# Router logits folded into the output projection of an attention and mixture-of-experts layer

## The chip, the cores and the metric

One core of one Trainium2 chip runs the whole layer in one launch. The metric is the device time of a run in microseconds (us); smaller is better. The engines are TensorE (PE, its weight loads PEld), VectorE (DVE), ScalarE (ACT), GpSimd (POOL) and SyncE (SP); each runs its own list of instructions in order and waits on semaphores.

## What is computed

The reference, cut to what matters. x has 2048 rows of 256, the context 2 x 77 rows, there are 16 heads and 8 experts of 256 -> 1024 -> 256 with 384 places each.

```
x = x + tanh(g_xattn) * (sparsemax_attention(layernorm(x), ctx) @ Wo + bo)
n = layernorm(x)
logits = n @ router_w.T
chosen_e = argmax(softmax(logits)); chosen_p = max(softmax(logits))
pos = place of the row in its expert; kept = pos < 384
buf[chosen_e, pos] = n * kept
h = gelu(buf @ w1 + b1); eo = h @ w2 + b2
x = x + tanh(g_ffn) * eo[chosen_e, pos] * chosen_p * kept
```

## The kernel before, in words

The rows are held as 16 chunks of 128 (`NCH`), 8 of each batch (`CB`). The stages follow one another.

Setup and query loop. SP loads constants, weights and x; ACT's queue loads the small vectors, among them the biases of L562 to L567, whose count PE waits for (L1135). DVE normalises chunk after chunk (`normed`, L784). For each chunk PE turns it (`turn_input`, L1182), ACT copies it out of PSUM to `xnT`, and PE forms the queries (`queries`, L1191, with the weights in the array and the chunk streaming); `turn_input(c + 2)` follows `queries(c)`. Between them stand `spread` and `variances` (L1201, L1208), from which DVE makes a first guess of sparsemax's threshold (`products` L797, `guess` L802), and `halved` (L791) makes a 16-bit copy of the queries.

Attention loop (L412 to L419). PE forms scores, four Newton steps follow between PE, ACT (`relu`, L618) and DVE (`mask`, `newton`), and at the end of a chunk the output is turned (L1300), copied by ACT (L622) and multiplied by Wo (`project`, L1306) into a PSUM bank, from which DVE adds it to x (`added`, L908) and measures the row statistics (`measured`, L914). A flag tells whether Newton has converged; a general loop stands behind it and is not entered.

Second norm and logits. DVE aggregates the statistics (`norm_scales`, L725), ACT takes the root (L671), DVE inverts it (L1013). Then a loop goes over the 16 chunks: `norm` (L1019) writes the normalised rows, ACT copies them to x for the dispatch (L675), PE turns them (L1443), ACT copies them to `xnT` (L677), PE multiplies them with the router's weights (L1450), DVE copies 8 logits (L1024):

```
for s in range(B):
    norm(0, s)
with dve.Fori(0, CB - 1) as i:
    for s in range(B):
        norm(i + 1, s)
        logits(i, s)
```

Meanwhile POOL makes the high 16-bit parts of the weights of experts 0 and 1 (`weights_high`, L528): 16 quarters, four of w1 and four of w2 for each expert. It begins at the first normalised chunk (L531).

Routing. DVE takes maximum, one-hot and places (L1039 to L1064); PE sums the places (L1465 to L1468). POOL waits for the indices (L538) and issues 16 indirect DMAs, one per chunk, that write the rows to their experts (L540). SP then loads the rows of the first two experts (L457).

Experts. PE turns the rows (L1478), DVE splits them into two 16-bit parts (`split_rows`, L1077 and L1080). `weights_low` (L1070) is the DVE counterpart of `weights_high`: it waits for each quarter of POOL's. PE's order for an expert is `up(0)`, then `up(f)`, `down(f - 1)` for each f; the first `down` waits for all 8 quarters of `weights_low` (`s_wl`, L1496) and for `hl` (L1086) of its block. SP loads expert e + 2's w1 behind the same 8 quarters (L475). For experts 2 to 7 POOL's quarters run in the expert loop (L542 to L545). At the end rows are gathered and added to x.

Of the kernel before, what the change touches and what calls it, by code (L numbers as in the profile page):

```python
# [7 lines left out]
ALU = mybir.AluOpType  # L8
# [7 lines left out]
P = 128  # L16
# [43 lines left out]
C_ONE = C_TRI + P  # L60
C_HEAD = C_ONE + P
# [51 lines left out]
def flamingo_layer(nc, x_d, ctx_d, gx_d, gf_d, wq_d, bq_d, wk_d, bk_d, wv_d, bv_d, wo_d, bo_d,  # L113
                   rw_d, w1_d, b1_d, w2_d, b2_d, cst_d, sel_d, neg_d, out_d):
    with ExitStack() as ctx:
# [53 lines left out]
        x = sb("x", [P, NCH, D])  # L169
        x1 = sb("x1", [P, NCH, D])  # L170
# [86 lines left out]
        mh = msk[:].bitcast(FP16)  # L257
        shift = xh[:].rearrange("p s k c -> p (s k c)")[:, 0:2 * B * D].bitcast(F32).rearrange("p (s d) -> p s d", s=B)
# [9 lines left out]
        var_bank = S[1][0:2 * Q, 2 * 512:3 * 512]  # L268
        X = [psum(f"X{s}", [P, 512]) for s in range(B)]
# [49 lines left out]
        s_n2 = sems("s_n2")  # L319
        s_n2p = sems("s_n2p")  # L320
        s_n2t = sems("s_n2t")
        s_n2c = sems("s_n2c")
        s_lgp = sems("s_lgp")
        s_lgc = sems("s_lgc")
# [107 lines left out]
        def _(sp):  # L432
# [55 lines left out]
        def _(gp):  # L488
# [65 lines left out]
        def _(act):  # L554

            for s in range(B):
                act.sem_inc(s_qc[s], 1)
                act.sem_inc(s_n2p[s], 1)
# [45 lines left out]

            turned_input(0)
# [90 lines left out]
        def _(dve):  # L696

            for s in range(B):
                dve.sem_inc(s_lgc[s], 1)
# [140 lines left out]

            links = [Link(dve, q) for q in fast.link]
# [710 lines left out]
```

## Time and profile before

| | us |
|---|---|
| median of 3 runs | 540.45 |
| lowest, highest run | 535.48, 544.28 |
| the profiled execution | 535.87 |
| its span, first to last instruction | 534.0 |
| PE busy in it | 376.0 (70%) |
| DVE busy | 343.0 (64%) |
| ACT busy | 215.7 (40%) |
| POOL busy | 162.2 (30%) |
| mean granted clock of TensorE, share of full | 0.883 |

Times in the rows are us from the span's start; L12 is line 12 of the kernel before. PEclk is the granted clock as a share of 2.4 GHz; 0.50 is 1.2 GHz. A row of the chain of waits gives start, length and what the end of the program waited for at that time. A timeline row gives a run of like instructions with their count, and in brackets how long the engine had been idle and who ended that.

### The profile page before, as it was taken

To read this page: it belongs to the slowest core of one execution; us is meant where nothing else is said; L and a number is where in the kernel's file an instruction comes from. 1 tells how busy PE (TensorE), PEld (TensorE's weight loads), DVE (VectorE), ACT (ScalarE), POOL (GpSimd) and SP (SyncE) were. 2 spreads that over 40 slices of the span, in tenths; PEclk is the share of its full clock that TensorE was granted. 3 is DMA by queue.
4 is the path that set the end of the run, shared out by engine and by line. 5 is a ranking of instruction groups with operands and counts; after the bars stand their busy time and mean duration, and the time that the engine had idled before them with its cause. 6 is when DMAs were issued, how large, how long until landed. Compare 5 with 4: busy or idle time off the path is not lost.

```text
span 534.0 us, 11737 instructions
## 1 busy us (share of the span) xinstructions
PE 376.0 (70%) x4338; PEld 292.4 (55%) x4338; DVE 343.0 (64%) x830; ACT 215.7 (40%) x400; POOL 162.2 (30%) x192
## 2 busy tenths in 40 slices
PE   2888788888878878888547600798788779779500
PEld 2587577676766666766336600465556546556300
DVE  6876457666666777677647540288798797885222
ACT  1255455555555555555224500243434334334200
POOL 5098000000000000000039165008447555570073
PEclk9979989999999999999855555699999999999855
DMA  8970000000000000000000012406336246120045
GB/s 240 377 276 1 0 2 4 1 0 0 0 0 0 0 0 0 0 0 0 1 2 0 2 69 93 162 2 227 106 120 225 73 154 193 58 94 29 31 138 177
DMA packets 26220, 38.13 MB, mean 71 GB/s; under 512 B 1779, under 2 KB 22618, under 8 KB 25943
## 3 DMA queue, kind: packets, MB, share of 16 engines
q1 hardware_dynamic: 23792, 32.87, 18.5%
q0 software_dynamic: 1536, 4.20, 2.4%
q10 hardware_dynamic: 871, 0.78, 0.6%
q8 instruction: 14, 0.23, 0.2%
q14 instruction: 7, 0.06, 0.0%
HBM read 27.35 MB, written 10.49 MB: 71 GB/s over the span
## 4 chain that ended last, share of the span: by engine, by line
PE 45%; DVE 30%; issue 15%; POOL 3%; DMA 3%; ACT 2%; DVEq 1%; ACTq 1%; POOLq 0%
PE S L1123 13%; PE S L1501 8%; PE S L1489 7%; PE X L1123 6%; DVE qT L1086 4%; DVE VB L1070 4%; DVE rlo L854 4%; PE X L1306 3%; DVE hT L871 3%; POOL qT L550 3%; PE S L1191 2%; DVE xn L1019 2%; PE S L1450 1%; DVE x L908 1%; DMA b1r<-b_dram 1%
## 5 line engine op out<-in xcount | busy, mean ns | idle before, releaser
L618 ACT ACTIVATE r<-S 128x768 f16<-128x768 f32 (+1 forms) x160 | 107.2, 703 | 90.6 <-PE S L1123 90.6
L1501 PE MATMUL S<-r,qT 128*128 128x256 f16 x384 | 74.2, 275 | 26.1 <-DVE qT L1086 25.9
L687 ACT ACTIVATE qT<-S,b1e 128x384 f16<-128x384 f32 x64 | 37.2, 581 | 127.8 <-PE S L1489 127.8
L1086 DVE TENSOR_TENSOR qT<-hT,qT 128x384 f16<-128x384 f32 x64 | 53.2, 832 | 39.4 <-ACT hT L689 39.2
L1123 PE MATMUL S<-partsT,nega 128*128 128x128 bf16 x640 | 53.4, 222 | 18.3 <-DVE partsT L884 14.8
L528 POOL TENSOR_TENSOR KB<-w,scale 128x512 f16<-128x512 f32 x32 | 43.6, 1392 | 73.7 <-PE S L1501 64.2
L519 POOL TENSOR_TENSOR rest<-delta 128x16 f32<-128x16 f32 x16 | 3.4, 215 | 203.1 <-DVE delta L895 203.1
L1501 PEld LDWEIGHTS S<-r,qT 128*128 128x128 f16 x384 | 37.6, 98 | 43.9 <-DVE qT L1086 32.9
L1123 PEld LDWEIGHTS S<-partsT,nega 128*128 128x128 bf16 x640 | 38.9, 98 | 30.7 <-DVE partsT L884 17.5
L1501 PE MATMUL S<-w2l,qT 128*128 128x256 f16 x192 | 52.6, 274 | 0.0
L528 POOL TENSOR_TENSOR r<-w,scale 128x512 f16<-128x512 f32 x32 | 49.0, 1561 | 11.0 <-DMA w<-w_dram 11.0
L1123 PE MATMUL S<-qT,KB 128*128 (+1 forms) x320 | 48.0, 291 | 0.8 <-issue 0.8
L1489 PE MATMUL S<-xh,KB 128*128 128x384 f16 x128 | 42.5, 332 | 2.1 <-issue 2.1
L848 DVE TENSOR_SCALAR msk<-r 128x512 f16<-128x512 f16 (+1 forms) x128 | 37.4, 318 | 8.0 <-ACT r L618 5.3
L1489 PE MATMUL S<-xl,KB 128*128 128x384 f16 x128 | 42.5, 332 | 0.0
L1489 PE MATMUL S<-xh,VB 128*128 128x384 f16 x128 | 42.5, 332 | 0.0
L1123 PEld LDWEIGHTS S<-qT,KB 128*128 128x128 f32 x320 | 41.1, 199 | 0.9 <-issue 0.9
L1123 PE MATMUL X<-r,indq 128*32 128x128 f16 x640 | 31.3, 222 | 11.7 <-DVE x L908 8.9
L1070 DVE SCALAR_TENSOR_TENSOR VB<-w,KB 128x512 f16<-128x512 f32 x32 | 37.1, 1186 | 0.0
L689 ACT ACTIVATE hT<-S,b1e 128x384 f32<-128x384 f32 x64 | 36.7, 574 | 0.0
L908 DVE SCALAR_TENSOR_TENSOR x<-X,tg,x 128x256 f32 (+1 forms) x16 | 7.7, 484 | 42.7 <-PE X L1306 42.7
L1123 PEld LDWEIGHTS X<-r,indq 128*32 128x32 f16 x640 | 19.4, 95 | 21.9 <-issue 13.1
(180 smaller groups left out, 709.5 us busy)
## 6 DMA issues: line engine op xcount, KB each, us to landing
w<-w_dram SPq DMA_DIRECT2D x16, 1024.0 KB, 8.6
dispatch_rows<-x SPq DMA_DIRECT2D x2, 1536.0 KB, 16.0
bufr<-dispatch_rows SPq DMA_DIRECT2D x8, 384.0 KB, 6.7
expert_rows<-eo SPq DMA_DIRECT2D x8, 384.0 KB, 3.0
x<-x_dram SPq DMA_DIRECT2D x4, 512.0 KB, 10.9
out_dram<-x SPq DMA_DIRECT2D x4, 512.0 KB, 3.4
b2b<-b_dram SPq DMA_DIRECT2D x8, 128.0 KB, 7.4
cst<-cst_dram SPq DMA_DIRECT2D x1, 352.5 KB, 2.8
```

What stands on the lines that cost most here:

```text
L528: nc.gpsimd.tensor_tensor(high[:, s, q], full[:, s, q], scale[:], ALU.mult).then_inc(s_wh, 1)
L550: gp.indirect_dma_start(out=yg[:, c, :], out_offset=None, in_=eo_d, in_offset=bass.IndirectOffsetOnAxis(ap=srci[:, c:c + 1], axis=0)).then ...
L618: nc.scalar.activation(rh[:, s, a * P:b * P], S[s][:, a * P:b * P], ACT.Relu).then_inc(fast.relu[s], 1)
L687: nc.scalar.activation(hh[:, f, :], bank, ACT.Gelu, bias=b1e[:, s, f:f + 1], scale=1 / WS)
L689: nc.scalar.activation(hT[:, f % 2, :], bank, ACT.Gelu, bias=b1e[:, s, f:f + 1], scale=1 / WS).then_inc(s_ge, 1)
L848: nc.vector.tensor_scalar(mh[:, s, cols], rh[:, s, cols], 0.0, FLOOR if k <= PASSES else 0.0, ALU.is_gt, ALU.max).then_inc(fast.mask[s], 1)
L854: nc.vector.scalar_tensor_tensor(rlo[:, s, cols], S[s][:, cols], 0.0, rh[:, s, cols], ALU.max, ALU.subtract).then_inc(fast.low[s], 1)
L1070: nc.vector.scalar_tensor_tensor(part[:, s, q], full[:, s, q], WS, high[:, s, q], ALU.mult, ALU.subtract).then_inc(s_wl, 1)
L1086: nc.vector.tensor_tensor(hl[:, f, :], hT[:, f % 2, :], hh[:, f, :], ALU.subtract).then_inc(s_hl, 1)
L1123: return mm(out, lhsT, rhs, start=first, stop=True, skip_group_check=True)
L1489: last = mm(S[0][:, (f % 2) * 512:(f % 2) * 512 + CAP], w1_part(w, s, k, f), r[:, s, k, :], start=n == 0, stop=n == len(products) - 1)
L1501: last = mm(S[1][:, 512 * t:512 * t + D], h[:, f, t * P:(t + 1) * P], w2_part(w, s, f), start=f == 0 and n == 0, stop=f == FT - 1 and n == 2)
```

## The change

The logit of a row is rs * (x1 . r - mean * sum(r)), with r a row of the router's weights and x1 = x + bo' + tanh(g) * (o @ Wo). So Wo times the router's weights becomes 8 more columns of Wo (`woe`, 264 wide), x times the router's weights is formed in the query loop (from the normalised chunks, scaled back by sd), and both are added in `added`, so that 8 more columns of x1 hold x1 . r. Behind the attention loop only the mean and the scale are applied, on all 16 chunks at once; the loop over chunks goes. ACT writes the normalised rows for the dispatch. x and x1 get rows of 264. POOL makes only w1 of expert 0 before the dispatch, and w2 of expert 0 and all of expert 1 behind it; DVE's w2 quarters of expert 0 move behind `split_rows`, and the gate's arithmetic moves behind the w1 quarters. One DMA more loads bo as rows. The general loop gets the same 264 columns.

```
@@ -58,6 +58,7 @@
+XW = D + E
@@ -142,9 +143,10 @@
-        wo = sb("wo", [P, DH, D])
+        woe = sb("wo", [P, DH, XW])
+        wo = woe[:, :, 0:D]
...
-        bcol = sb("bcol", [P, 4])
+        bcol = sb("bcol", [P, 6])
@@ -166,8 +168,12 @@
-        x = sb("x", [P, NCH, D])
-        x1 = sb("x1", [P, NCH, D])
+        xe = sb("x", [P, NCH, XW])
+        x1e = sb("x1", [P, NCH, XW])
+        x, x1 = xe[:, :, 0:D], x1e[:, :, 0:D]
+        of_rows = sb("of_rows", [P, DH + 2, E])
+        router_wo, router_sum, router_bo = of_rows[:, 0:DH, :], of_rows[:, DH, :], of_rows[:, DH + 1, :]
+        minus = sb("minus", [P, NCH])
@@ -255,6 +261,8 @@
+        woT = oT[:].rearrange("p s g t -> p (s g t)")
+        bo_cols = xl[:].rearrange("p s k c -> p (s k c)")[:, 0:2 * D].bitcast(F32).rearrange("p (k m) -> p k m", k=DH)
@@ -266,6 +274,7 @@
+        router_bank = S[0][:, 0:(NCH + DH + 2) * E]
@@ -443,8 +455,8 @@
             for k in range(2):
-                sp.dma_start(buf_d[k * half:(k + 1) * half, :].rearrange("(p r) d -> p (r d)", p=P),
-                             x1[:, 0:half // P, :].rearrange("p c d -> p (c d)")).then_inc(s_zero, 16)
+                sp.dma_start(buf_d[k * half:(k + 1) * half, :].rearrange("(p r) d -> p r d", p=P),
+                             x1[:, 0:half // P, :]).then_inc(s_zero, 16)
@@ -521,24 +533,26 @@
-            def weights_high(s, loads):
+            def weights_high(s, loads, layers=(0, 1)):
...
+                    if j // 4 not in layers:
+                        continue
...
-            gp.wait_ge(s_n2[0], 1)
-            for s in range(2):
-                weights_high(s, 16)
+            gp.wait_ge(s_after, 1)
+            weights_high(0, 16, (0,))
...
-            for s in range(B):
-                gp.wait_ge(s_n2p[s], CB + 1)
...
+                gp.wait_ge(s_rows, c + 1)
...
+            weights_high(0, 16, (1,))
+            weights_high(1, 16)
@@ -555,12 +569,12 @@
+                             (rows[4:6, :], bo_d.rearrange("(g p) -> g p", p=P)),
@@ -602,6 +616,8 @@
+            act.wait_ge(s_woT, 1)
+            nc.scalar.copy(woT, X[1][:, :]).then_inc(s_woc, 1)
@@ -669,14 +685,11 @@
             nc.scalar.activation(sd[:], mv[:, :, 1], ACT.Sqrt, bias=eps[:, 0:1]).then_inc(s_sd, 1)
-            with act.Fori(0, CB) as i:
-                for s in range(B):
-                    act.wait_ge(s_n2[s], i + 1)
-                    nc.scalar.copy(x[:, bass.ds(i + CB * s, 1), :], xn[:, s:s + 1, :]).then_inc(s_n2p[s], 1)
-                    act.wait_ge(s_n2t[s], i + 2)
-                    nc.scalar.copy(xnT[:, s].rearrange("p k t -> p (k t)"), X[s][:, 0:D]).then_inc(s_n2c[s], 1)
+            act.wait_ge(s_minus, 1)
+            for c in range(NCH):
+                nc.scalar.activation(x[:, c, :], x1[:, c, :], ACT.Identity, bias=minus[:, c:c + 1], scale=rs[:, c:c + 1]).then_inc(s_rows, 1)
...
-            nc.scalar.activation(t3[:].rearrange("p c e -> p (c e)"), t3[:].rearrange("p c e -> p (c e)"), ACT.Exp).then_inc(s_ex, 1)
+            nc.scalar.activation(lg[:].rearrange("p c e -> p (c e)"), lg[:].rearrange("p c e -> p (c e)"), ACT.Exp).then_inc(s_ex, 1)
@@ -734,10 +746,13 @@
             dve.wait_ge(s_smT, 1)
-            nc.vector.tensor_copy(bcol[:], X[0][:, 0:4])
+            nc.vector.tensor_copy(bcol[:], X[0][:, 0:6])
...
+            for k in range(DH):
+                ins = nc.vector.tensor_scalar(bo_cols[:, k, :], cst[:, C_ONE:C_ONE + P], bcol[:, 2 * DH + k:2 * DH + k + 1], None, ALU.mult)
+            ins.then_inc(s_cols, 1)
@@ -838,6 +853,24 @@
+            wide = lambda ap: ap.unsqueeze(2).to_broadcast([P, NCH, E])
+            row = lambda ap: ap.unsqueeze(1).to_broadcast([P, NCH, E])
+            each = lambda c: row(cst[:, c:c + E])
+            dve.wait_ge(s_lx, 1)
+            nc.vector.tensor_tensor(t3[:], router_bank[:, 0:NCH * E].rearrange("p (c e) -> p c e", e=E), wide(sd[:]), ALU.mult)
+            nc.vector.tensor_copy(of_rows[:].rearrange("p k e -> p (k e)"), router_bank[:, NCH * E:]).then_inc(s_lr, 1)
...
+            def logits_of_input():
...
+                dve.wait_ge(s_lr, 1)
+                nc.vector.tensor_copy(woe[:, :, D:XW], router_wo).then_inc(s_rt, 1)
+                nc.vector.tensor_tensor(oh[:], wide(mv[:, :, 0]), row(router_sum), ALU.mult).then_inc(s_rt, 1)
+                dve.wait_ge(s_rt, 2)
+                nc.vector.tensor_tensor(t3[:], t3[:], oh[:], ALU.add).then_inc(s_rt, 1)
+                dve.wait_ge(s_rt, 3)
+                nc.vector.scalar_tensor_tensor(xe[:, :, D:XW], row(router_bo), tg[:, 0:1], t3[:], ALU.mult, ALU.add).then_inc(s_rt, 1)
+                dve.wait_ge(s_rt, 4)
@@ -905,8 +938,8 @@
                 dve.wait_ge(s_xb, i + CB * s + 1)
-                nc.vector.scalar_tensor_tensor(x1[:, bass.ds(c, 1), :], X[s][:, OUT_AT:OUT_AT + D].unsqueeze(1), tg[:, 0:1],
-                                               x[:, bass.ds(c, 1), :], ALU.mult, ALU.add).then_inc(fast.x1[s], 1)
+                nc.vector.scalar_tensor_tensor(x1e[:, bass.ds(c, 1), :], X[s][:, OUT_AT:OUT_AT + XW].unsqueeze(1), tg[:, 0:1],
+                                               xe[:, bass.ds(c, 1), :], ALU.mult, ALU.add).then_inc(fast.x1[s], 1)
@@ -936,6 +969,7 @@
                     guess(3)
+                    logits_of_input()
@@ -1009,45 +1043,24 @@
             norm_scales()
+            dve.wait_ge(s_var, 2)
+            nc.vector.tensor_tensor(oh[:], wide(mv[:, :, 0]), row(router_sum), ALU.mult).then_inc(s_after, 1)
+            dve.wait_ge(s_after, 1)
+            link(nc.vector.tensor_tensor(t3[:], x1e[:, :, D:XW], oh[:], ALU.subtract))
...
-            def norm(i, s):
...
-            def logits(i, s):
...
+            nc.vector.scalar_tensor_tensor(minus[:], mv[:, :, 0], -1.0, rs[:], ALU.mult, ALU.mult).then_inc(s_minus, 1)
+            link(nc.vector.tensor_tensor(lg[:], t3[:], wide(rs[:]), ALU.mult))
...
-            nc.vector.tensor_tensor(t3[:], lg[:], wide(lmax[:]), ALU.subtract).then_inc(s_sh, 1)
-            link(nc.vector.tensor_tensor(oh[:], lg[:], wide(lmax[:]), ALU.is_equal))
+            nc.vector.tensor_tensor(oh[:], lg[:], wide(lmax[:]), ALU.is_equal)
+            link(nc.vector.tensor_tensor(lg[:], lg[:], wide(lmax[:]), ALU.subtract))
+            dve.sem_inc(s_sh, 1)
...
-            dve.wait_ge(s_ex, 1)
-            link(nc.vector.tensor_reduce(out=t2[:], in_=t3[:], axis=AX_X, op=ALU.add))
-            link(nc.vector.reciprocal(gate[:], t2[:]))
-            link(nc.vector.tensor_scalar(gate[:], gate[:], tg[:, 1:2], None, ALU.mult))
@@ -1099,9 +1111,16 @@
             nc.vector.tensor_copy(b1e[:, 0, :], b1T[:, 0:FT]).then_inc(s_b1e, 1)
-            for j in range(NQ):
+            for j in range(NQ // 2):
...
+            dve.wait_ge(s_ex, 1)
+            link(nc.vector.tensor_reduce(out=t2[:], in_=lg[:], axis=AX_X, op=ALU.add))
+            link(nc.vector.reciprocal(gate[:], t2[:]))
+            link(nc.vector.tensor_scalar(gate[:], gate[:], tg[:, 1:2], None, ALU.mult))
+            nc.vector.tensor_tensor(gate[:], gate[:], kept[:], ALU.mult)
...
+            for j in range(NQ // 2, NQ):
+                weights_low(0, 0, j)
@@ -1132,8 +1150,8 @@
             last.then_inc(s_cxT, 1)
-            pe.wait_ge(s_small, 16 * 5)
-            nc.tensor.transpose(X[0][:, 0:4], rows[0:4, :], ident[0:4, 0:4])
+            pe.wait_ge(s_small, 16 * 6)
+            nc.tensor.transpose(X[0][:, 0:6], rows[0:6, :], ident[0:6, 0:6])
@@ -1208,13 +1226,34 @@
+            def logits_of(c):
...
+                for k in range(DH):
+                    last = mm(router_bank[:, c * E:(c + 1) * E], xnT[:, c % 2, k, :], rwT[:, k, :], start=k == 0, stop=k == DH - 1)
+                return last
...
+            for g in range(DH):
+                for k in range(DH):
+                    last = nc.tensor.transpose(X[1][:, (g * DH + k) * P:(g * DH + k + 1) * P], wo[:, g, k * P:(k + 1) * P], ident)
+            last.then_inc(s_woT, 1)
...
+            pe.wait_ge(s_woc, 1)
...
+            pe.wait_ge(s_cols, 1)
+            at = lambda n: router_bank[:, (NCH + n) * E:(NCH + n + 1) * E]
+            by_router = [[woT[:, (g * DH + k) * P:(g * DH + k + 1) * P] for k in range(DH)] for g in range(DH)]
+            by_router += [[cst[:, C_ONE:C_ONE + P]] * DH, [bo_cols[:, k, :] for k in range(DH)]]
+            for n, sides in enumerate(by_router):
+                for k in range(DH):
+                    mm(at(n), sides[k], rwT[:, k, :], start=k == 0, stop=k == DH - 1)
...
+                last = logits_of(c)
+                if c == NCH - 1:
+                    last.then_inc(s_lx, 1)
@@ -1225,6 +1264,7 @@
                 pe.wait_ge(s_qc[u], CB + 1)
+            pe.wait_ge(s_lr, 1)
@@ -1303,7 +1343,7 @@
                 for g in range(DH):
-                    last = mm(X[s][:, OUT_AT:OUT_AT + D], oT[:, s, g, :], wo[:, g, :], start=g == 0, stop=g == DH - 1)
+                    last = mm(X[s][:, OUT_AT:OUT_AT + XW], oT[:, s, g, :], woe[:, g, :], start=g == 0, stop=g == DH - 1)
@@ -1365,6 +1405,7 @@
                 pe.wait_ge(s_vx, NT)
+                pe.wait_ge(s_rt, 1)
@@ -1437,31 +1478,7 @@
-            def turn_normed(i, s):
...
-            def logits(i, s):
...
```

## Rows read from the trace of the kernel before

**Rows 1.** Chain of waits, end of attention to first expert: start us, us, what.
```profile
273.50 1.18 DVE mv L725 x16
...
287.24 1.51 DVE xn L1019
...
308.42 0.19 DVE srci L1064
...
335.32 1.51 PE X L1478 x6
```
**Rows 2.** Busy by stretch: length, PE, PEld, DVE, ACT, POOL, PEclk, DMA, GB/s.
```profile
28.70:32.00 3.30, 3.28 (x15) 3.30 (x16) 2.21 (x6) 1.24 (x4) 3.06 (x16) 0.50 1.05 366
32.00:36.00 4.00, 4.00 (x32) 4.00 (x31) 2.96 (x5) 2.31 (x9) 3.76 (x13) 0.82 1.04 363
...
44.00:48.00 4.00, 2.96 (x23) 2.43 (x22) 3.18 (x6) 2.00 (x7) 3.65 (x5) 1.00 0.00 0
...
277.00:303.00 26.00, 20.74 (x92) 18.68 (x92) 16.33 (x31) 12.44 (x31) 19.15 (x16) 0.50 0.00 0
```
**Rows 3.** Timeline of POOL: start us, us, engine, line, op, out<-in, count [idle before].
```profile
275.88 5.10 POOL L528 TENSOR_TENSOR KB<-w,scale 128x512 f16<-128x512 f32 x4 [9.50 <-issue]
...
309.56 1.37 POOL L540 DMA_INDIRECT dispatch_rows<-x,dsti  x1 [13.41 <-DVE srci L1064]
...
329.79 0.96 POOL L540 DMA_INDIRECT dispatch_rows<-x,dsti  x1 [0.30 <-issue]
...
366.60 6.31 POOL L528 TENSOR_TENSOR r<-w,scale 128x512 f16<-128x512 f32 x4 [1.71 <-DMA w<-w_dram]
```
**Rows 4.** Timeline of DVE, start of attention and routing.
```profile
56.55 0.69 DVE L791 CAST w2l<-qT 128x1024 f16<-128x1024 f32 x1 [0.44 <-ACT qT L596]
...
303.24 0.28 DVE L1041 TENSOR_TENSOR oh<-lg,lmax 128x128 f32<-128x128 f32 x1
303.56 0.29 DVE L1042 TENSOR_TENSOR oh<-oh,cst 128x128 f32<-128x128 f32 x1
...
304.53 0.23 DVE L1045 CAST ohb<-oh 128x128 bf16<-128x128 f32 x1
...
306.19 0.29 DVE L1055 TENSOR_TENSOR t<-X,oh 128x128 f32<-128x128 f32 x1
...
308.58 2.49 DVE L1070 SCALAR_TENSOR_TENSOR VB<-w,KB 128x512 f16<-128x512 f32 x4
...
337.81 1.01 DVE L1080 TENSOR_TENSOR xl<-X,xh 128x384 f16<-128x384 f32 x2
```
**Rows 5.** Timeline of DVE in the expert loop, while POOL works.
```profile
359.52 1.47 DVE L1086 TENSOR_TENSOR qT<-hT,qT 128x384 f16<-128x384 f32 x1
...
366.81 3.44 DVE L1070 SCALAR_TENSOR_TENSOR VB<-w,KB 128x512 f16<-128x512 f32 x2
```
**Rows 6.** Chain of waits, query loop, start of attention, logits loop.
```profile
31.19 1.71 PE S L1191 x8
...
34.54 0.89 PE S L1191 x8
...
56.54 3.08 PE S L1123 x30
...
285.71 0.67 PE S L1450 x4
```
**Rows 7.** Timeline of PE, query loop and start of the first expert.
```profile
40.26 0.44 PE L1182 MATMUL X<-cst,xn 128*128 128x128 f32 x2 [1.06 <-DVE xn L784]
...
342.74 0.40 PE L1501 MATMUL S<-r,qT 128*128 128x256 f16 x1
...
344.12 0.27 PE L1501 MATMUL S<-w2l,qT 128*128 128x256 f16 x1
```
**Rows 8.** Timeline of ACT and its DMA queue.
```profile
2.27 0.28 ACTq L567 DMA_DIRECT2D rows<-bk_dram  x1
...
275.87 0.41 ACT L675 COPY x<-xn 128x256 f32 x1 [0.87 <-DVE xn L1019]
```

More of the change, by code:

```diff
@@ L318, in flamingo_layer @@
         s_qc = sems("s_qc")
[L319 to L324, printed above, removed]
+        s_cols = sem("s_cols")
+        s_woT = sem("s_woT")
+        s_woc = sem("s_woc")
+        s_lx = sem("s_lx")
+        s_lr = sem("s_lr")
+        s_rt = sem("s_rt")
+        s_minus = sem("s_minus")
+        s_rows = sem("s_rows")
+        s_after = sem("s_after")
         s_ohb = sem("s_ohb")
@@ L991, in attend @@
                         dve.wait_ge(q.y, B * i + s + 1)
[L992 to L993 removed]
+                        nc.vector.scalar_tensor_tensor(x1e[:, bass.ds(c, 1), :], S[s][:, 1024:1024 + XW].unsqueeze(1), tg[:, 0:1],
+                                                       xe[:, bass.ds(c, 1), :], ALU.mult, ALU.add).then_inc(q.x1, 1)
                     for s in range(B):
@@ L1011, in _ @@
             norm_scales()
+            dve.wait_ge(s_var, 2)
+            nc.vector.tensor_tensor(oh[:], wide(mv[:, :, 0]), row(router_sum), ALU.mult).then_inc(s_after, 1)
+            dve.wait_ge(s_after, 1)
+            link(nc.vector.tensor_tensor(t3[:], x1e[:, :, D:XW], oh[:], ALU.subtract))
             dve.wait_ge(s_sd, 2)
             link(nc.vector.reciprocal(rs[:], sd[:]))
-            def norm(i, s):
-                c = i + CB * s
-                dve.wait_ge(s_n2t[s], i + 1)
-                dve.wait_ge(s_n2p[s], i + 1)
-                nc.vector.tensor_scalar(xn[:, s:s + 1, :], x1[:, bass.ds(c, 1), :], mv[:, bass.ds(c, 1), 0:1].squeeze(2),
-                                        rs[:, bass.ds(c, 1)], ALU.subtract, ALU.mult).then_inc(s_n2[s], 1)
-            def logits(i, s):
-                dve.wait_ge(s_lgp[s], i + 1)
-                nc.vector.tensor_copy(lg[:, bass.ds(i + CB * s, 1), :], S[s][:, 0:E].unsqueeze(1)).then_inc(s_lgc[s], 1)
-            for s in range(B):
-                norm(0, s)
-            with dve.Fori(0, CB - 1) as i:
-                for s in range(B):
-                    norm(i + 1, s)
-                    logits(i, s)
-            for s in range(B):
-                logits(CB - 1, s)
-            for s in range(B):
-                dve.wait_ge(s_lgc[s], CB + 1)
-            wide = lambda ap: ap.unsqueeze(2).to_broadcast([P, NCH, E])
-            each = lambda c: cst[:, c:c + E].unsqueeze(1).to_broadcast([P, NCH, E])
+            nc.vector.scalar_tensor_tensor(minus[:], mv[:, :, 0], -1.0, rs[:], ALU.mult, ALU.mult).then_inc(s_minus, 1)
+            link(nc.vector.tensor_tensor(lg[:], t3[:], wide(rs[:]), ALU.mult))
             link(nc.vector.tensor_reduce(out=lmax[:], in_=lg[:], axis=AX_X, op=ALU.max))
-            nc.vector.tensor_tensor(t3[:], lg[:], wide(lmax[:]), ALU.subtract).then_inc(s_sh, 1)
-            link(nc.vector.tensor_tensor(oh[:], lg[:], wide(lmax[:]), ALU.is_equal))
+            nc.vector.tensor_tensor(oh[:], lg[:], wide(lmax[:]), ALU.is_equal)
+            link(nc.vector.tensor_tensor(lg[:], lg[:], wide(lmax[:]), ALU.subtract))
+            dve.sem_inc(s_sh, 1)
             link(nc.vector.tensor_tensor(oh[:], oh[:], each(C_REV), ALU.mult))
@@ L1057, in _ @@
             link(nc.vector.tensor_scalar(kept[:], pos[:], float(CAP), None, ALU.is_lt))
-            link(nc.vector.tensor_tensor(gate[:], gate[:], kept[:], ALU.mult))
             link(nc.vector.tensor_tensor(dstf[:], base[:], pos[:], ALU.add))
@@ L1126, in _ @@
                 pe.sem_inc(s_xt[s], 1)
-                pe.sem_inc(s_n2t[s], 1)
             pe.wait_ge(s_cst, 16)
@@ L1430, in attend @@
                         for g in range(DH):
-                            last = mm(S[s][:, 1024:1024 + D], oT[:, s, g, :], wo[:, g, :], start=g == 0, stop=g == DH - 1)
+                            last = mm(S[s][:, 1024:1024 + XW], oT[:, s, g, :], woe[:, g, :], start=g == 0, stop=g == DH - 1)
                         last.then_inc(q.y, 1)
@@ L1438, in _ @@
                 attend(general)
-            def turn_normed(i, s):
-                pe.wait_ge(s_n2[s], i + 1)
-                for k in range(DH):
-                    last = nc.tensor.transpose(X[s][:, k * P:(k + 1) * P], xn[:, s, k * P:(k + 1) * P], ident)
-                last.then_inc(s_n2t[s], 1)
-            def logits(i, s):
-                pe.wait_ge(s_n2c[s], i + 1)
-                pe.wait_ge(s_lgc[s], i + 1)
-                for k in range(DH):
-                    last = mm(S[s][:, 0:E], xnT[:, s, k, :], rwT[:, k, :], start=k == 0, stop=k == DH - 1)
-                last.then_inc(s_lgp[s], 1)
-            for s in range(B):
-                turn_normed(0, s)
-            with pe.Fori(0, CB - 1) as i:
-                for s in range(B):
-                    logits(i, s)
-                    turn_normed(i + 1, s)
-            for s in range(B):
-                logits(CB - 1, s)
             pe.wait_ge(s_ohb, 1)
-            for s in range(B):
-                pe.wait_ge(s_lgc[s], CB + 1)
             acc(X[0][:, 0:NCH * E], trib[:], ohb[:].rearrange("p c e -> p (c e)"), True)
```

4 lines of the change are left out of this document (removed).

## The prediction

> **What bounds the kernel now.** I read the stages off the busy slices of the page and then the chain of waits, from the end of the attention loop on. The row statistics end at 273.50 + 1.18 = 274.68 and the last index is ready at 308.61 [rows 1]; the first indirect DMA of the dispatch begins at 309.56 [rows 3]. Between them lie 34.9 us, most of them the loop of second norm and logits. The reader should see there that DVE's `norm` takes 1.51 us on the chain [rows 1], 16 times in turn with PE's 0.67 us of logits [rows 6], and that PE stays at 0.50 of its clock through 277 to 303 although its records fill 20.74 of 26 us [rows 2]. Next I read the timeline of POOL: it works from 275.88 in quarters of 5.10 / 4 = 1.27 us [rows 3], and I take a `norm` to be so long because it waits for a quarter's end. From the dispatch on everything is one chain: 16 indirect DMAs from 309.56 to 330.75 [rows 3], the load, the turn at 335.32 [rows 1], the split until 338.82 [rows 4], the experts. So this stage is worth what it lasts, and what is added in front of the attention loop, or between the dispatch and the first expert's second product, is paid in full, unless its engine waits there.
>
> **The logits loop goes (gain 23.3 us).** After the statistics DVE has twelve steps up to the one-hot in bf16: mean times sum, subtract, reciprocal, minus, scale, maximum, equal, subtract, times order, maximum, equal, cast. A linked step on 128x128 starts 0.32 after the one before (303.24 to 303.56), the cast lasts 0.23 [rows 4]; nine at 0.32, two on 128x16 at some 0.2 (0.19 for the last index [rows 1]) and the cast make 3.5 us. From the cast's end to the place sums' arrival 306.19 - 304.76 = 1.4 us passed [rows 4], of which I take 1.3, since part of it was DVE's own work; base (two steps) hides in it. From there to the last index 308.61 - 306.19 = 2.4 [rows 1, 4], less one gate step of 0.2. Index to dispatch: 0.95 [rows 1, 3]. Sum 8.0 us in place of 34.9: 27.0 less, if nothing disturbs.
>
> POOL disturbs. Its four w1 quarters now start with the first of the twelve steps and last four times about 1.3 us. While POOL runs quarters, a DVE step with two SBUF inputs waits for the quarter's end: 1.47 us for a step at 359.52, 3.44 for two at 366.81 [rows 5], against 2.49 for four when POOL was idle [rows 4]. Subtract comes before the first quarter; minus, scale, equal and subtract each wait out one, so the twelve steps reach the fourth quarter's end, about 6.0 us after the statistics, with four steps (1.2 us) to go: 7.2 instead of 3.5. Cost 3.7, gain 23.3. Bounds: 27.0 if small steps slip between quarters, 22.5 if one more step is caught. The Trainium skill (SBUF — State Buffer, Who interferes with whom) says that the port pair shared by VectorE and GpSimd is an exclusive lock, taken by a two-input VectorE op against a GpSimd op that reads SBUF, and not by a reduction. By it all four two-input steps wait and the two maxima don't, and the stage comes to the same 23.3; no routing step ran beside POOL in this trace, so the rows alone show it only for wide steps.
>
> ACT's 16 normalised rows at 0.41 each [rows 8] take 6.6 us from minus on, and POOL uses them one per 1.27 us, more than 7 us later: hidden. Without that cover 6.6 us would stand in front of the dispatch.
>
> **The query loop pays (8.9 us).** PE is most of the chain from 28.7 to 56, but for gaps like 1.06 us at 40.26 [rows 7]. The four transposes of Wo fall into its wait before the first chunk: nothing. The router's products are 8 matmuls, 16 records; four records with 8 columns took 0.67 us at 1.2 GHz [rows 6], so 2.7 us before the first `queries`, where the clock is 0.50 [rows 2]. Each chunk adds four records: 0.67 at 1.2 GHz, 0.335 at 2.4 (an estimate by halving, as the queries go from 1.71 to 0.89 [rows 6]). In the two chunks before the clock rises, near 33.4 (0.50, then 0.82 of the stretch [rows 2]), 2.7 + 1.3 = 4.0 us of work is added. If the clock rises at the same time, work then pending runs at double speed and the delay is 1.9; if it rises as much later as the router's products last, 3.6. I take 2.7. Chunks 2 to 5 add 4 x 0.335 = 1.3. Chunks 6, 10 and 14 lie in gaps where PE waits for DVE and add 0.2 in all; chunks 7 to 9 add 0.7 after a gap of 0.3; 11 to 13 add 1.0. Sum 5.9. The scores began at 56.54 [rows 6] as soon as ACT had the last queries; they now also wait for `s_lr`, behind DVE's cast of 0.69 [rows 4], the scaling (0.3) and a copy (0.2): 1.1 more. The scores, and all of ACT and DVE behind them, queue there. `logits_of_input` stands in DVE's order before a mask that PE waits for: three linked steps at 0.32 and a copy, 1.0 us. 264 instead of 256 columns are 3% of 16 projections and additions: 0.5. One DMA more in front of the last small load: 0.3 (an issue took 0.28 [rows 8]). Sum 5.9 + 1.1 + 1.0 + 0.5 + 0.3 = 8.8, with rounding 8.9. Bounds: 6.0 (four records as short as 0.22, the clock unmoved) and 13.9 (0.67 in every chunk, the router's 2.7 in full).
>
> **The first expert pays (5.9 us).** The twelve quarters that POOL made during the logits loop now start when the dispatch has been issued; in the old times that is 330.75. The four w2 quarters of expert 0 are done at 336.1, then expert 1's eight follow, at up to 6.31 / 4 = 1.6 us each beside DVE [rows 3], until some 348. DVE's split reads PSUM and ends at 338.82 as before [rows 4]. Then it makes its four w2 quarters beside POOL at 3.44 / 2 = 1.7 us each [rows 5] instead of 0.62 [rows 4]: done at 345.6, not 341.4. `hl` follows at 1.47 [rows 5]: 347.1. The first `down` began at 342.74 [rows 7]; it waits 4.4 us. ACT's GELU of f = 2, the next `up` and SP's load of expert 2's w1 queue behind (that load has until POOL needs it, after expert 0). PE's clock had risen by 344.12, its record falling from 0.40 to 0.27 [rows 7]; that took from 338.82, 5.3 us, and after the stall it starts at 1.2 GHz again. I put 3 us more at half speed: 1.5 us. Bounds: 0 (DVE's w2 done at 341.4, uncontended) and 8 (POOL holds DVE through two more steps, clock later). Nothing later absorbs it: PE is at work all through expert 0. DVE's quarters of w1 now end before the dispatch's second DMA or so; a gain of at most 0.4, left out.
>
> **Sum.** 23.3 - 8.9 - 5.9 = 8.5 us less. The profiled execution took 535.87, so it would take 527.4; the median of the runs shown, 540.45, lies 4.6 higher, so 532.0 as a median of runs. About 2% (10.8 us) is what a measurement of this kernel can tell from no change; this forecast is 1.6%.
>
> **Rivals.**
> 1. POOL costs the routing nothing. For it: steps of 0.3 us are shorter than the pauses between quarters may be; against it: wide steps that last 0.62 alone [rows 4] took 1.72 each beside POOL [rows 5], and the pauses cannot be seen. Gain 27.0 - 8.9 - 5.9 = 12.2: 528.3.
> 2. The first expert is covered: DVE's w2 quarters are done before `hl`. For it: POOL's w2 quarters are done at 336.1, before DVE asks; against it: POOL goes on with expert 1 and DVE's 3.44 for two [rows 5]. Gain 23.3 - 8.9 = 14.4: 526.1; with rival 1 as well 522.4.
> 3. Slower: PE is granted 1.2 GHz in the query loop, as it was in the loop that made the logits. For it: 277 to 303 at 0.50 with PE's records at 80% [rows 2]. Against it: 44 to 48 at 1.00 with 74% [rows 2], and the queries stay. Price: from chunk 2 on some 23 us of PE work at full clock takes twice as long, less 2 us of gaps: 21. 21 - 8.5 = 12.5 slower: 553. It turns the sign once more than some six of the fourteen chunks run at the low clock.
>
> **Chances.** Forecast 0.60, rival 1 0.15, rival 2 (with or without 1) 0.15, rival 3 0.10. The bounds of the three terms give from 27.0 - 6.0 = 21.0 less to 22.5 - 13.9 - 8 = 0.6 less: 519.5 to 539.9 on the median's base; the forecast alone 526 to 537. I give 519 to 541, with rival 3's full price left out. Over 2% faster is a quarter of the forecast's own spread, two thirds of rival 1 and nearly all of rival 2: 0.38. Slower by over 2% is the far half of rival 3 and a little more: 0.07. Within 2%: 0.55.
>
> **What would show it.** Dispatch's first DMA 10 to 12 us after the statistics, and minus, scale, equal and subtract at about 1.3 us each beside POOL's four quarters: the gain. Statistics ending 7 to 11 us later than 274.68, records of the new products at 0.08 us apart with PEclk 1.00 from 36 us on: the loss in front. The first `down` some 8 us, not 4, after the first `up`, and DVE's w2 steps at 1.7 us: the loss at the experts. The prediction is wrong if the routing takes 8 us, if the first `down` starts as early as before, or if PEclk is 0.50 in the query loop.

## The result and the profile after

The changed kernel takes 533.93 us (median of 20 runs, 526.84 to 539.90) where the kernel before takes 540.91 (20 runs): a ratio of 0.9844, 95% interval 0.9811 to 0.9877. That is 7.0 us less, where 8.5 were forecast; 533.93 lies within the range, 1.9 above the forecast of 532.0, and within 2% of the time before. The ratios here and below leave out runs more than 1.5% above the fastest of the same kernel; of the changed kernels only the combined one (f3) has such runs, three of seven, the profiled one among them.

The profiled execution took 533.99, span 532.1. It must not be set against the profiled execution of before as it stands, since the first row statistics begin to be aggregated at 28.07 us here and at 24.19 there, and this is not the change's doing alone: another execution of the kernel before (g4 below, 538.75 us) has the late setup too. So the stages are read against that one; times are us from the span's start.

| | before (g4) | after | difference |
|---|---|---|---|
| first statistics aggregated | 28.12 | 28.07 | -0.05 |
| first `queries` | 32.65 | 35.66 | +3.01 |
| scores begin | 59.78 | 68.70 | +8.92 |
| statistics end | 277.87 | 290.52 | +12.65 |
| first dispatch DMA | 312.69 | 301.64 | -11.05 |
| first `up` | 342.07 | 330.29 | -11.78 |
| first `down` | 345.89 | 339.63 | -6.26 |
| span's end | 536.9 | 532.1 | -4.8 |

By stages: the front loses 12.65, the routing gains 23.7 (34.82 becomes 11.12), dispatch and load gain 0.73, the experts lose 6.98 (194.83 becomes 201.81).

The timeline of VectorE after the change, routing and first expert (start, length, engine, line, operation, out<-in, count, in brackets the idle time before and who ended it):

```profile
289.35 1.17 DVE L737 BATCH_NORM_AGGREGATE mv<-stats 128x2 f32<-128x6 f32 x16 [1.56 <-issue]
290.55 0.29 DVE L1047 TENSOR_TENSOR oh<-mv,of_rows 128x128 f32<-128x128 f32 x1
...
291.50 0.83 DVE L1052 SCALAR_TENSOR_TENSOR minus<-mv,rs 128x16 f32<-128x16 f32 x1
292.25 0.28 DVE L1053 TENSOR_TENSOR lg<-t,rs 128x128 f32<-128x128 f32 x1
292.56 0.28 DVE L1055 TENSOR_REDUCE lmax<-lg 128x16 f32<-128x128 f32 x1
292.88 0.92 DVE L1056 TENSOR_TENSOR oh<-lg,lmax 128x128 f32<-128x128 f32 x1
293.72 1.35 DVE L1057 TENSOR_TENSOR lg<-lg,lmax 128x128 f32<-128x128 f32 x1
295.22 1.13 DVE L1059 TENSOR_TENSOR oh<-oh,cst 128x128 f32<-128x128 f32 x1
...
297.03 0.23 DVE L1062 CAST ohb<-oh 128x128 bf16<-128x128 f32 x1
...
330.11 8.99 DVE L1082 SCALAR_TENSOR_TENSOR w2l<-w,r 128x512 f16<-128x512 f32 x4
339.03 1.01 DVE L1098 TENSOR_TENSOR qT<-hT,qT 128x384 f16<-128x384 f32 x2
```

The timeline of GpSimd after the change, same stretch:

```profile
290.99 5.22 POOL L542 TENSOR_TENSOR KB<-w,scale 128x512 f16<-128x512 f32 x4 [8.79 <-issue]
301.64 1.42 POOL L552 DMA_INDIRECT dispatch_rows<-x,dsti  x1 [5.44 <-issue]
...
326.94 4.92 POOL L542 TENSOR_TENSOR KB<-w,scale 128x512 f16<-128x512 f32 x4
331.83 4.92 POOL L542 TENSOR_TENSOR r<-w,scale 128x512 f16<-128x512 f32 x4
```

The reader should lay the two over each other. The sixteen `norm` steps are gone (0.40 to 1.51 us each in the trace of before, 1.18 in the median); the twelve steps that stand in their place run from 290.55 to 297.26, 6.7 us. Four of them, with two inputs in SBUF, last 0.83 to 1.35 where they last 0.17 to 0.29 undisturbed, and each ends about when one of the four quarters from 290.99 on ends; the maximum between them takes its 0.28. At the experts the four w2 steps take 8.99 in all, in the trace's view of that tile 0.677, 0.678 (median) and 7.191 at most: one step waits until GpSimd's whole stretch is over at 331.83 + 4.92 = 336.75, the other three then take their usual 0.68. ScalarE's sixteen normalised rows (292.36 to 300.33) lie beside all this and are done before the dispatch at 301.64 asks for the first.

The timeline of TensorE after the change, query loop, scores and first expert:

```profile
35.66 2.05 PE L1209 MATMUL S<-xnT,wq 128*128 128x128 f32 x8
37.50 0.86 PE L1232 MATMUL S<-rwT,xnT 128*128 128x8 f32 x4
...
41.56 1.28 PE L1209 MATMUL S<-xnT,wq 128*128 128x128 f32 x8
42.67 0.51 PE L1232 MATMUL S<-rwT,xnT 128*128 128x8 f32 x4
...
68.70 2.34 PE L1142 MATMUL S<-qT,KB 128*128 128x128 f32 x12 [1.66 <-DVE of_rows L861]
...
339.63 0.40 PE L1518 MATMUL S<-r,qT 128*128 128x256 f16 x1 [5.34 <-DVE qT L1098]
```

and its chain of waits in the front (start, length, what):

```profile
32.59 3.21 PE S L1251 x16
...
37.71 0.65 PE S L1232 x4
...
42.83 0.35 PE S L1232 x4
...
68.70 4.71 PE S L1142 x30
```

Sixteen records of the router's products stand before the first `queries` for 3.21 us; each chunk then carries four more, 0.65 at 1.2 GHz and 0.35 at 2.4. The scores wait 1.66 us for `of_rows` and last 4.71 where they lasted 3.08 [rows 6]. The first `down` begins 9.34 after the first `up`, where it was 3.82 in g4, after a stall of 5.34.

### The profile page after: what moved, and what is told of

The parts are those of the page before. It is cut to its first block, busy times and chain, and to the rows that moved or that the text cites. A ratio compares the mean times of both kernels' runs of the same rounds, so it can differ in the third digit from the quotient of the medians.

```text
span 532.1 us, 11502 instructions
## 1 busy us (share of the span) xinstructions
PE 374.4 (70%) x4326; PEld 291.5 (55%) x4326; DVE 337.9 (64%) x810; ACT 213.4 (40%) x385; POOL 159.1 (30%) x192
## 4 chain that ended last, share of the span: by engine, by line
PE 47%; DVE 29%; issue 15%; POOL 3%; DMA 2%; ACT 2%; DVEq 1%; ACTq 1%; POOLq 0%
PE S L1142 14%; PE S L1518 8%; PE S L1506 7%; PE X L1142 6%; DVE qT L1098 5%; DVE VB L1082 4%; DVE rlo L887 4%; PE X L1346 3%; PE S L1209 3%; DVE hT L904 3%; POOL qT L564 3%; DVE x L941 1%; DMA b1r<-b_dram 1%; PE X L1200 1%; DVE xh L1089 1%
## 5 line engine op out<-in xcount | busy, mean ns | idle before, releaser
L1142 PE MATMUL S<-partsT,nega 128*128 128x128 bf16 x640 | 54.7, 225 | 18.4 <-DVE partsT L917 14.8
L542 POOL TENSOR_TENSOR r<-w,scale 128x512 f16<-128x512 f32 x32 | 47.2, 1504 | 12.0 <-DMA w<-w_dram 12.0
L941 DVE SCALAR_TENSOR_TENSOR x<-X,tg,x 128x264 f32 (+1 forms) x16 | 7.9, 493 | 44.3 <-PE X L1346 44.3
```

What stands on the lines that cost most here:

```text
L1142: return mm(out, lhsT, rhs, start=first, stop=True, skip_group_check=True)
```

## The experiments

Each edit is made to the changed kernel. The theory to be tried: GpSimd's quarters hold up VectorE and cost time in the routing and at the first expert, and the products on TensorE cost what the front loses. Its rivals stand in the expectations. "Rest" is the time from the first `up` to the span's end: 194.83 in g4, 201.81 in the changed kernel. It differs between executions of like expert stages: 194.83 to 195.97 in the three of the kernel before, 201.0 to 204.8 in after, g3, e2 and e4.

**e1: GpSimd's quarters of expert 1 wait until the first expert is under way.**

```diff
             weights_high(0, 16, (1,))
+            gp.wait_ge(s_hl, 4)
             weights_high(1, 16)
```

> The changed kernel, but POOL waits until DVE has made the first two hl blocks of expert 0 before it makes expert 1's eight quarters. Theory A (the first expert is late because DVE's four w2 quarters wait for POOL's expert-1 quarters): DVE's four w2 steps last some 2.5 us in all instead of 8.99, the first down starts about 4 us behind the first up instead of 9.3, PE's clock rises some 5 us behind the first up, and the run is 5 to 6.5 us shorter than the changed kernel. Theory B (the w2 quarters are late because they were moved behind the dispatch at all, whoever works beside them): the first down stays at 8 us or more, and the time does not move by more than 1 us.

533.84 us, ratio 0.9889 (0.9808 to 0.9970), no less than the changed kernel. The first `down` is back at 3.81 after the first `up`, yet the rest takes 203.14. The timeline of VectorE in e1 shows where the time went:

```profile
343.00 1.62 DVE L1099 TENSOR_TENSOR qT<-hT,qT 128x384 f16<-128x384 f32 x1
344.54 3.42 DVE L1083 SCALAR_TENSOR_TENSOR VB<-w,KB 128x512 f16<-128x512 f32 x2
347.89 1.61 DVE L1099 TENSOR_TENSOR qT<-hT,qT 128x384 f16<-128x384 f32 x1
```

and the timeline of TensorE in e1:

```profile
349.55 0.28 PE L1519 MATMUL S<-r,qT 128*128 128x256 f16 x1 [2.74 <-DVE qT L1099]
```

The eight quarters of expert 1 meet VectorE's steps a few blocks later, at 1.6 to 1.7 us each, and TensorE waits there. Taking the stall away moved the loss; it did not remove it. So the first `down` came as theory A has it and the time did not, and theory B fails by the first `down`.

**e2: the w1 quarters of expert 0 start after the one-hot instead of after the statistics** (one execution, 531.88 us).

```diff
-            gp.wait_ge(s_after, 1)
+            gp.wait_ge(s_ohb, 1)
             weights_high(0, 16, (0,))
```

> The changed kernel, but POOL's four w1 quarters wait for the one-hot (the last of the twelve steps) instead of the first step. Theory A (two-input DVE steps wait for POOL's quarters): from the first step to the cast's end 3.5 us instead of 6.7, no step over 0.35 us; the index chain behind it then has its two-input steps slowed by up to 2 us, and the first dispatch DMA comes about 10 us after the statistics, up to 1.5 us earlier than the 11.1 of the changed kernel. Theory B (the slow steps wait for ACT's reads of x1 or for semaphores): the steps stay at 0.8 to 1.35 us.

The timeline of VectorE in e2:

```profile
287.03 0.17 DVE L1052 SCALAR_TENSOR_TENSOR minus<-mv,rs 128x16 f32<-128x16 f32 x1
...
291.52 0.75 DVE L1070 TENSOR_SCALAR kept<-pos 128x16 f32<-128x16 f32 x1
292.30 1.19 DVE L1071 TENSOR_TENSOR dstf<-base,pos 128x16 f32<-128x16 f32 x1
293.53 1.19 DVE L1072 TENSOR_SCALAR dstf<-dstf,cst 128x16 f32<-128x16 f32 x1
```

`minus` is back at 0.17 and the twelve steps take 3.5 us, but the quarters, now from 289.74 on, catch three steps of the places. Two of these, L1070 and L1072, are TENSOR_SCALAR steps with one tensor input (0.17 and 0.23 us undisturbed), as are the `norm` steps of before, 0.41 us once GpSimd's quarters there have ended and up to 1.51 during them: not only steps with two tensor inputs are held up. From the statistics to the dispatch it takes 10.48 in place of 11.12. Again the cost moves with the quarters. The time of this one execution says nothing of the edit, since its first statistics come at 23.60.

**e3: no products in front.** It leaves out the input's share of the logits: the products on TensorE, the turned Wo and the scaling; constants send each chunk's rows to one expert. The 264 columns and VectorE's other steps stay.

```diff
-            for n, sides in enumerate(by_router):
-                for k in range(DH):
-                    mm(at(n), sides[k], rwT[:, k, :], start=k == 0, stop=k == DH - 1)
...
-                last = logits_of(c)
...
-            nc.vector.tensor_tensor(t3[:], router_bank[:, 0:NCH * E].rearrange("p (c e) -> p c e", e=E), wide(sd[:]), ALU.mult)
+            nc.vector.memset(of_rows[:], 0.0).then_inc(s_lr, 1)
```

> The changed kernel without the transposes of Wo, the router's products and the chunks' products in the query loop; the input's share of the logits is left out and replaced by constants that send each chunk to one expert. Theory A (the products are PE time on the chain, and the scores wait for the scaling behind the last one): the first scores start 7 to 9 us earlier than the 68.7 of the changed kernel if the clock behaves alike in the setup, and the run is 7 to 10 us shorter. Theory B (most of the loss in front is the clock in the setup, and not the products): the first scores start 3 to 4 us earlier and the run is under 5 us shorter.

524.38 us, 0.9708 (0.9628 to 0.9789). With the first statistics at 28.47, the scores begin at 60.35 and the statistics end at 278.46: 0.57 and 0.59 later than in g4, of which 0.35 is the start. So 12 of the 12.65 us in front hang on the products and their scaling; the 264 columns, the additional DMA and the steps of `logits_of_input`, which are all still there, leave nothing that this execution shows. The run gains 9.6 and not 12, as the rest takes 203.87 here, 2.1 more than in the changed kernel, with the rows sent to other experts.

**e4: the scaling and the copy before `halved(3)`'s cast.**

```diff
-            halved(3)
             dve.wait_ge(s_lx, 1)
             nc.vector.tensor_tensor(t3[:], router_bank[:, 0:NCH * E].rearrange("p (c e) -> p c e", e=E), wide(sd[:]), ALU.mult)
...
+            halved(3)
```

> The changed kernel, but DVE scales the products and copies the router's rows ahead of its last cast of the queries instead of behind it. Theory A (the scores wait for these two steps, queued behind the cast): the first scores start when ACT has the last queries, some 1.2 us earlier, PE idles about 0.9 us there instead of 1.66, and the run is 1 to 3 us shorter, the more if PE's clock no longer falls there. Theory B (that wait is covered by the rest of the first half): no change within 0.5 us.

531.68 us, 0.9881 (0.9789 to 0.9972): 2.2 us below the changed kernel, which its four runs (529.43 to 534.90) do not set clear of it. The gap before the scores falls from 1.66 to 0.68 us and the scores run at full clock, in the timeline of TensorE in e4 and, for comparison, in that of another execution of the changed kernel (g3):

```profile
67.42 1.58 PE L1142 MATMUL S<-qT,KB 128*128 128x128 f32 x12 [0.68 <-DVE of_rows L860]
```

```profile
70.42 1.57 PE L1142 MATMUL S<-qT,KB 128*128 128x128 f32 x12 [1.67 <-DVE of_rows L861]
```

The wait of 1.0 us is shown. That it also sets the clock is not: g3 has the longer gap and twelve records in 1.57 all the same. With a gap of 1.66 or 1.67 the twelve records take 2.34 to 2.90 in four executions (after, e1, f1, f2) and 1.57 to 1.58 in two (g3, e2); with 0.68 they take 1.58 in all four (e4, f3, g1, g2).

**f1 and f2: ScalarE makes the high quarters.** In f1, whose edit is shown, all sixteen; in f2 all but the four of w1 of expert 0, which stay with GpSimd and after which ScalarE begins.

```diff
-            gp.wait_ge(s_after, 1)
-            weights_high(0, 16, (0,))
...
-            weights_high(0, 16, (1,))
-            weights_high(1, 16)
...
+            for s in range(2):
+                for j, (full, high, _, q) in enumerate(QUARTERS):
+                    if j % 4 == 0:
+                        act.wait_ge((s_w1 if j == 0 else s_w2)[s], 16)
+                    nc.scalar.activation(high[:, s, q], full[:, s, q], ACT.Identity, scale=WS).then_inc(s_wh, 1)
             nc.scalar.activation(warm_up[:], eps[:], ACT.Gelu)
```

> ScalarE makes all sixteen high quarters of experts 0 and 1, GpSimd none. Theory A (VectorE loses its time to GpSimd's quarters, in the twelve steps and in the first expert): from the statistics' end to the first dispatch 7.9 us where the changed kernel has 11.1 (twelve steps 3.5), first down 3.8 us after the first up where it has 9.3, from the first up to the end about 195 where it has 201.8; in all some 9 to 10 us less than the changed kernel. Theory B (the quarters' time is given back elsewhere, as it was when only their start was put off): the twelve steps 3.5, but from the first up to the end 200 or more, and no more than 4 us less than the changed kernel.

> GpSimd keeps the four w1 quarters of expert 0; ScalarE makes the other twelve. Theory A: routing as in the changed kernel (11.1 us from statistics to the first dispatch), first down 3.8 us after the first up, from the first up to the end about 195: 6 to 7 us less than the changed kernel, and 3.2 more than with all sixteen on ScalarE. Theory B: from the first up to the end still 200 or more, the time within 1 us of the changed kernel's.

f1 takes 524.52 us, 0.9706 (0.9665 to 0.9748); f2 takes 527.58, 0.9756 (0.9691 to 0.9821). From the statistics to the dispatch 8.04 (f1) and 11.12 (f2), from the first `up` to the first `down` 3.82 in both, the rest 194.07 and 193.89. The timeline of VectorE in f1, with the rows that answer to those of after:

```profile
291.03 0.17 DVE L1053 SCALAR_TENSOR_TENSOR minus<-mv,rs 128x16 f32<-128x16 f32 x1
...
291.76 0.29 DVE L1057 TENSOR_TENSOR oh<-lg,lmax 128x128 f32<-128x128 f32 x1
291.97 0.28 DVE L1058 TENSOR_TENSOR lg<-lg,lmax 128x128 f32<-128x128 f32 x1
...
326.95 2.49 DVE L1083 SCALAR_TENSOR_TENSOR w2l<-w,r 128x512 f16<-128x512 f32 x4
```

and the timeline of ScalarE in f1:

```profile
300.73 2.17 ACT L694 ACTIVATE KB<-w 128x512 f16<-128x512 f32 x4
```

Theory A of these two holds at both places, and its rival, that the time is given back elsewhere, falls: f1 is 9.4 us below the changed kernel, and f2, which cures the experts alone, 6.4. Both prices can be read off: 3.1 us in the routing, some 7 to 8 at the experts.

**f3: f1, with the scaling ahead of the cast as in e4 and the router's products spread over the query loop.**

```diff
                 last = logits_of(c)
+                for n, sides in enumerate(by_router):
+                    if c == (6, 6, 10, 14)[n]:
+                        for k in range(DH):
+                            mm(at(n), sides[k], rwT[:, k, :], start=k == 0, stop=k == DH - 1)
```

> All sixteen quarters on ScalarE, the scaling and the copy ahead of the fourth half's threshold, and the four groups of router products put behind chunks 6, 6, 10 and 14 of the query loop. If the front's loss is made of the products ahead of the first query (3.2 us) and the wait at the scores (1.3): the first query 4.5 us after the first statistics where the changed kernel has 7.6, the scores some 4 us earlier, and 3 to 6 us less than with ScalarE's quarters alone, 516 to 520. Rival: the low clock of TensorE follows the setup and eats the room, so that the products cost the same wherever they stand: within 1 us of ScalarE's quarters alone.

516.56 us as the median of all seven runs; the ratio, 0.9518 (0.9469 to 0.9566), is that of the four lowest, 513.39 to 516.56. It is the best kernel here, 17.4 us below the changed one and 24 below the one before. It gains 8 us on f1, within the 516 to 520 that was expected but more than the 3 to 6 that was put for it. The two edits that it adds to f1 are not told apart. In its profiled execution (522.92, the highest of its seven) the first `queries` begin 4.69 after the first statistics where it was 7.59, but the scores at 66.92, only 1.2 before f1's. That left open what the other 6.8 us are, hence the executions that follow.

**g1 to g4 and b1: the same kernels again, with a profile.** No edit: g1 and g2 are f3, g3 is the changed kernel, b1 and g4 are the kernel before.

> The kernel before, once more, with a profile. If the late first statistics (28 us in the changed kernel, 24.2 in the profile of before) are a matter of the clock in the setup that changes from run to run, they can end at either 24 or 28 here; if the change makes them late, at 24.

> The combined kernel once more, with a profile. Its seven runs lay in two groups, 513.4 to 516.6 and 521.5 to 522.9, and the profile was taken of the highest. If the clock of TensorE in the setup makes the groups: a run of the low group has its first statistics at about 24 us (27.9 in the profile of the high one) and its scores some 4 us earlier; a run of the high group at 28 again. If the groups are made elsewhere: the first statistics at 28 in a run of the low group.

> As the look before it: first statistics at about 24 us in a run of 513 to 517, at about 28 in a run of 521 to 523, if the setup's clock makes the two groups; no such tie if they are made elsewhere.

> The changed kernel once more. If the setup's clock changes from run to run by chance, the first statistics can come at 24 or 28, and with 24 the run is some 3 to 4 us below 534; if the change itself makes the setup slow, 28 again.

> The kernel before, a third look. By chance: 24 or 28, and with 28 the run is above 538; if only the changed kernel has the late setup: 24 again, whatever the time.

| kernel | time | first statistics | scores begin | statistics end |
|---|---|---|---|---|
| before, b1 | 537.23 | 24.29 | 56.26 | 275.17 |
| before, g4 | 538.75 | 28.12 | 59.78 | 277.87 |
| changed, g3 | 534.21 | 28.56 | 70.42 | 289.86 |
| combined, g1 | 512.28 | 24.24 | 60.88 | 279.52 |
| combined, g2 | 518.43 | 27.25 | 63.19 | 283.34 |
| combined, f3 | 522.92 | 27.94 | 66.92 | 287.92 |

The two timelines of TensorE in the setup, first of b1, then of g4, the same program:

```profile
16.26 0.65 PE L1154 MATMUL S<-bvr,cst 1*77 1x256 f32 x2
...
19.18 2.43 PE L1166 MATMUL S<-vs,sel 77*128 77x256 f32 x10
```

```profile
16.17 1.13 PE L1154 MATMUL S<-bvr,cst 1*77 1x256 f32 x2
...
21.15 4.47 PE L1166 MATMUL S<-vs,sel 77*128 77x256 f32 x10
...
34.91 1.20 PE L1191 MATMUL S<-xnT,wq 128*128 128x128 f32 x8
```

In b1 the records fall to about half their length from 16 us on, in g4 they do not, though the work ahead of them is the same; the first statistics come 3.8 us later. The late setup is seen in both kernels (one of the three profiles of before, nine of the eleven of kernels with the change), the early one too, so it is not of the change alone; whether the change makes it likelier, so few can't say. The expected tie holds for f3 in part: the lowest run has its first statistics at 24 and the highest at 28, but g2 lies between them with 27.25, and its scores come 3.7 us before f3's. Of these 3.0 are made in the query loop, by when its records reach full length: eight of `queries` take 1.06 from 34.06 on in g1 and from 34.53 on in g2, and 1.28 only at 41.41 in f3. With the products behind chunks 6, 6, 10 and 14 full length is reached 7.3, 9.8 and 13.5 us after the first statistics, with all of them ahead of the first `queries` 12.9 to 19.2 us after them (after, g3, e1, e2, e4, f1, f2). That fits f3's gain over f1; but the same program moves by 6 us in this, so a pair of executions doesn't show it. Nor is the front all: from the scores to the statistics' end f3 takes 2.4 us more than g1 and from the first `up` to the end 2.3 more, and what makes that is not traced.

## Why the prediction was right, and which step of it missed

The forecast of a small gain, under 2%, held, and its three terms are the three that the trace shows. Rivals 1 and 2 did not come about: the routing takes 11.1 us and not 8, and the first expert is not covered. Rival 3 came about in a small part: the query loop's records reach full length with its third chunk (42 us), in g3 with the fourth (45) and in e1 and f2, whose front is the same, only with the fifth (48), where the kernel before reaches it with the second or third.

1. **Logits loop, 23.3.** Measured 23.7 against g4. Twelve steps in 6.7 instead of 7.2, four of them held up by a quarter each, as forecast, but not the four that were named: `scale` slipped in behind a quarter's end (0.28), and the product with the order waited in its place (1.13). f1 and f2 put the price of this at 3.1, where the prediction had 3.7; undisturbed the stage takes 8.04 (f1), for 8.0 forecast. The prediction's reading that all sixteen `norm` steps of before last 1.51 was wrong (0.40 to 1.51), but no term of the sum uses it. The maximum at 0.28 beside the quarters, and two-input steps at 0.83 to 1.35, agree with what the Trainium skill states of reductions and of two-input operations (SBUF — State Buffer, Who interferes with whom).
2. **Query loop and front, 8.9.** This step missed, though inside its bounds of 6.0 to 13.9: 12.65 in the profiled execution, 12.0 in g3, which starts 0.4 later than g4. The single prices were near: 3.2 for the router's products (2.7 forecast), 0.35 and 0.65 per chunk (0.335 and 0.67), 1.0 for the wait at the scores (1.1). What was mis-sized is the term for the clock. The prediction put 2.7 us, at most 3.6, of delay up to chunk 2; its queries begin at 41.56 where they begin at 36.16 in g4 [rows 6 give the two rates], 5.4 later, and in g3 chunk 3 comes 7.6 later, 0.4 of it the start. Not only the added work runs at 1.2 GHz: chunk 1, which g4 has nearly at full rate (1.20 for eight records at 34.91), runs at half rate as well. In before and b1 chunk 1 takes 1.91 too; counted from the first statistics, chunk 2 comes 4.6 later than in before, which is all of the added 3.2 and 2 x 0.65 at 1.2 GHz. The prediction let the clock win back part of that, and here it won back none. From chunk 2 to the scores 3.5 were added, for 4.3 forecast. Behind the scores 1.5 was forecast; e3, which keeps the steps and the columns that this was put for, has 0.0 there, g3 1.35, the profiled execution 3.7, of which 1.6 is scores at half rate; the rest of these is not traced, and three executions of the kernel before differ by 0.8 over the same stretch. The miss is not of one execution: from the first statistics to the scores it takes 31.66 to 32.35 in the three of before and 39.98 to 43.29 in the six with the changed front (after, g3, e1, e2, f1, f2), so 7.6 to 11.6 more, where 5.9 + 1.1 + 0.3 = 7.3 was forecast.
3. **First expert, 5.9.** Measured 6.98, in g3 8.0. The mechanism was VectorE's w2 quarters beside GpSimd's, as forecast, and the first `down` came 9.3 after the first `up`, for 8 forecast. But it is one step held for 7.19 us and not four at 1.7. e1 shows that the stall itself is not the price: without it the same eight quarters cost as much a few blocks later.
4. **Not in the sum.** Dispatch and load took 0.73 less.

Against g4 the terms add up: 23.7 + 0.7 - 12.65 - 6.98 = 4.8, and 538.75 - 533.99 is 4.76. The prediction's sum was 8.5, and the medians differ by 7.0. So two losses were put too small by 3.8 and 1.1 and one gain by 0.4, and a gain of 0.7 was left out. That the medians show 2.2 more than this pair of executions is within what the clock in the front moves from one execution to the next (3.8 us in the setup alone) and is not traced further: all three profiles of the kernel before (535.87, 537.23, 538.75) lie under its median of 540.91. So that the median came within 1.9 us of the forecast is in part luck; by the traced terms the forecast gain was too large by 3.7.

Of the markers, the dispatch (11.1 us after the statistics) and the first `down` (9.3 after the first `up`) held. The statistics end 15.8 us later than 274.68, and 12.65 later than in g4, where 7 to 11 was named. Of the four steps named at about 1.3 us only the subtraction is near (1.35; `minus` 0.83, `equal` 0.92, `scale` 0.28). The w2 steps at 1.7 us were not there. And PEclk is 1.00 from 36 us on while the records are at half rate up to 42, so the two disagree there, and the rates above are read from the record lengths.

## What to carry to other kernels

When an engine's work is moved out of a loop that goes away, it lands beside something else: list what VectorE does at the new place beside GpSimd. Here its steps with two SBUF inputs waited there, and some with one (`norm`, and L1070 and L1072 in e2); a reduction beside the quarters did not (0.28), and a later start of the quarters only moved the cost. Giving the work to ScalarE, which had nothing to do for 28.9 us there (303.46 to 332.41), took all of it back (9.4 us). Work that was added where the matmul engine runs at the low clock was paid in full at that clock (4.6 us up to the third chunk), and beside g4 with old work that ran slow too (chunk 1 at 1.91 for 1.20), so try to put it behind the point where the records shorten; f3, which does so, is the best kernel here, though its gain is not split by edit.

## What the runs showed of the hardware that was not expected

- VectorE's step of 7.19 us, begun at 330.11, was held through more than five of GpSimd's quarters in a row (up to 336.75, each 1.23); in g3, e2, e3 and e4 the same step takes 7.00 to 7.27. At other places of the same kernel and in e1 the two took turns, 1.7 us a step against 1.4 to 1.6 a quarter. The forms are the same; what makes them take turns in the one place and not in the other was not tried.
- The windows of the changed kernel show a granted clock of 1.00 in a stretch in which eight records of `queries` take 1.91 us and later, at the same 1.00, 1.06. The column reads 1.00 in every stretch from 8 to 50 us of this execution, the setup's included, so whether it shows the clock there at all stays open (columns: stretch, length, busy time and count of PE, PEld, DVE, ACT, POOL, PEclk, DMA, GB/s):

```profile
36.00:42.00 6.00, 6.00 (x31) 6.00 (x31) 2.22 (x4) 1.82 (x6) 5.68 (x19) 1.00 0.27 89
44.00:48.00 4.00, 4.00 (x39) 3.91 (x38) 2.23 (x3) 2.58 (x8) 3.52 (x5) 1.00 0.00 0
```

- By the record lengths, the same program has its clock rise in the setup or not, 24 or 28 us to the first statistics, and reach full rate with the query loop's second to fourth chunk (g2, g1, f3). In the combined kernel the scores begin at 60.88 (g1) or at 66.92 (f3), 6.0 of the 10.6 us between its lowest and highest profiled execution.
